# A two-layer attention and fp4 feed-forward kernel on 8 cores: bursts by tile of queries with both parities, block 1's first tile brought forward, layer norm roots on ScalarE, and block 0's feed-forward in a shared PSUM bank

### What does this kernel compute?

```python
x = x + layernorm(attn(layernorm(x)))
x = x + layernorm(ffn(layernorm(x)))

def attn(x):                       # two layers, each with a residual
    x = x + global_latent(rmsnorm(x, norm1_w))   # causal over all 2048 tokens
    x = x + local_gqa(rmsnorm(x, norm2_w))       # causal, window of 64
    return x
# both layers: q, k, v, rope, q and k normalised, softmax(q k / 4) v, then @ wo

def ffn(x):                        # every operand quantised to fp4 in blocks of 16
    h = silu(fp4(x) @ fp4(w_gate).T) * (fp4(x) @ fp4(w_up).T)
    return fp4(h) @ fp4(w_down).T
```

### Which lines change?

A burst now belongs to one tile of 128 queries and holds both parities, 256 columns of each, so that a score matmul has 256 columns in place of 512. Bursts number 52 in place of 55. The sums are kept by tile (`SO`), and a tile's quotients, projection and second-layer projections are steps of their own: the halo of both blocks, block 0's two tiles, and block 1's first and second tile. Block 1's first tile has its fixed bursts, projection and second-layer projections ahead of block 0's local bursts or among the second tile's fixed bursts; only the second tile follows the last global burst. The halo tile of both blocks is one item in place of two half tiles. The weights of gate and up lie in quarters of 176 columns side by side, so that a quarter of both fits in one bank; tiles 0 and 1 take their eight quarters through bank 7, each waiting for the one before. The silu of all four tiles is made of exponential, logarithm and exponential. The reciprocal roots of the layer norms are a logarithm and an exponential on ScalarE in place of three steps on GpSimd, and their subtraction and multiplication are one VectorE step in place of one ScalarE step. VectorE also adds the last residual, and dequantises the last tile's z and h alone, GpSimd those of the first three. The rounding to fp4 is planned step by step and not as one run of seven. The order of all steps (PLAN) is new.

```diff
+HALO = 1
+OWN_TILES = [[0, 3], [2, 4]]
...
-HALF_WIDE = ("own1", "hh", "local1")
...
-FIRST = [(kind, blk, o, u) for u in range(2)
-         for kind, blk, o in (("own", 0, 0), ("own1", 0, 1), ("halo", 0, 0), ("own", 1, 0), ("own1", 1, 1))]
-FLEXES = [[("flex", f, o, u) for u in range(2) for o in range(OWN)] for f in range(SLOTS)]
-HALOS = [("hh", 0, 0, 0)] + [("flexh", f, 0, 0) for f in range(SLOTS)]
-HALOS1 = [("hh", 1, 0, 0)] + [("fixedh", 0, p, 0) for p in range(FIXED // 2)]
-
-PARTS = [(0, 0, FIXED), (1, 0, FIXED // 2), (1, FIXED // 2, FIXED)]
-LOCAL_AFTER = 2
-FIXEDS = [[("fixed", 0, o, u) for o in range(lo, hi)] for u, lo, hi in PARTS]
-LOCAL = [[(kind, blk, o, u) for u in range(2) for kind, o in (("local", 0), ("local1", 1))] for blk in range(2)]
-PAST = FLEXES[0] + HALOS + sum(FLEXES[1:], [])
-GLOBAL = FIRST + PAST + HALOS1 + sum(FIXEDS[:LOCAL_AFTER], []) + LOCAL[0] + sum(FIXEDS[LOCAL_AFTER:], [])
-BURSTS = GLOBAL + LOCAL[1]
+FIRST = [("own", 0, 0, 0), ("halo", 0, 0, 0), ("own", 1, 0, 0), ("own", 0, 1, 0), ("own", 0, 1, 1), ("halo", 0, 1, 0),
+         ("own", 1, 1, 0), ("own", 1, 1, 1)]
+FLEXES = [[("flex", s, o, k) for o in range(OWN) for k in range(OWN)] for s in range(SLOTS)]
+HALOS = [("hh", 0, 0, 0)] + [("flexh", s, 0, 0) for s in range(SLOTS)]
+HALOS1 = [("fixedh", 1, 0, p) for p in range(FIXED // 2)]
+FIXEDS = [[("fixed", 1, o, k) for k in range(FIXED)] for o in range(OWN)]
+LOCAL = [[[("local", blk, o, 0), ("edge", blk, o, 0)] for o in range(OWN)] for blk in range(2)]
+PAST = FLEXES[0] + HALOS + FLEXES[1] + HALOS1 + FLEXES[2]
+GLOBAL = FIRST + PAST + FIXEDS[0] + LOCAL[0][0] + LOCAL[0][1] + FIXEDS[1]
+BURSTS = GLOBAL + LOCAL[1][0] + LOCAL[1][1]
...
+FLEX_CHAINS = [[FLEXES[s][1], FLEXES[s][3]] for s in range(SLOTS)]
+PAST_CHAINS = FLEX_CHAINS[0] + [HALOS[0], HALOS[2], HALOS[3]] + FLEX_CHAINS[1] + [HALOS1[-1]] + FLEX_CHAINS[2]
+LATE_CHAINS = [FIXEDS[0][-1], LOCAL[0][0][1], LOCAL[0][1][1], FIXEDS[1][-1], LOCAL[1][0][1], LOCAL[1][1][1]]
+OWN_CHAINS = [("halo", 0, 0, 0), ("own", 1, 0, 0), ("halo", 0, 1, 0), ("own", 1, 1, 1)]
+CHAINS = OWN_CHAINS + PAST_CHAINS + LATE_CHAINS
 OPENING = [SUMS[0]] + [SUMS[SUMS.index(b) + 1] for b in CHAINS[:-1]]
...
+ITEMS = [None, (0, 0), (0, 1), (1, 0), (1, 1)]
+TOGETHER = 3
+
+PIECES = [(0, None), (1, None)] + ITEMS[1:]
+
+GATES = [(i, [q], [7]) for i in range(2) for q in range(4)] + [(2, [0, 1], [4, 5]), (2, [2, 3], [4, 5]), (3, [0, 1], [0, 1]), (3, [2, 3], [2, 3])]
+
+
+def gates(i):
+
+    return sum(tile <= i for tile, _, _ in GATES)
...
-        SA, SB = sb("SA", [P, 2, BANK]), sb("SB", [P, 2, BANK])
-        SAh, SBh = sb("SAh", [P, BANK // 2]), sb("SBh", [P, BANK // 2])
-        tok, divided, taken = sb("tok", [P, 2, BANK]), sb("divided", [P, BANK]), sb("taken", [P, BANK])
-        inv_tok = sb("inv_tok", [P, 2, BANK // VW])
+
+        SO, SH = [sb("SA", [P, OWN, BANK]), sb("SB", [P, OWN, BANK])], sb("SH", [P, 2, BANK // 2])
...
-        MID_BANK = (7, 7, 7, 0, 1, 2)
-        O_BANK, Z_BANK, DOWN_BANK = (7, 7, 0, 1), (7, 7, 2, 6), (4, 5, 4, 5)
-        GU_BANKS = ((4, 5), (4, 5), (4, 5), (4, 5), (0, 1), (2, 3), (6, 7), (0, 1))
-        TH_BANKS = ((4, 5), (4, 5), (2, 3), (6, 7))
+        MID_BANK = (7, 7, 7, 7, 4)
+        O_BANK, Z_BANK, DOWN_BANK = (7, 7, 5, 0), (7, 7, 5, 1), (7, 7, 4, 0)
+        TH_BANKS = ((7, 7), (7, 7), (4, 5), (2, 3))
+        BLOCK_OF = {own_tile(blk, o): (blk, o) for blk in range(2) for o in range(OWN)}
         FTILE = [own_tile(blk, o) for blk in range(2) for o in range(OWN)]
 
...
                 if kind == "own":
+                    if k == o:
+                        for h in range(KVH):
+                            mm(bank(h), Ib[:], both(tri, 2 * DC), True, False)
+                    for u in range(2):
+                        for h in range(KVH):
+                            at = P * own_tile(a, k)
+                            last = mm(part(h, u, D), kown1[rows(h), u, at:at + P], q1[rows(h), :, base:base + P], k < o)
+                elif kind == "halo":
...
+                elif kind == "fixed":
+                    for u in range(2):
+                        for h in range(KVH):
+                            last = mm(part(h, u, D), kpast[rows(h), u, P * k:P * (k + 1)], q1[rows(h), :, base:base + P], True)
...
                 elif kind == "local":
                     for h in range(KVH):
-                        mm(by_parity(bank(h)[:, 0:2 * (P + WIN)]), Ib[:], both(band, DC), True, False)
-                        mm(by_parity(bank(h)[:, 2 * (P + WIN):BANK]), Ib[:], both(halo_band[a], DC), False, False)
+                        mm(bank(h), Ib[:], both(band, 2 * DC), True, False)
+                    for u in range(2):
+                        for h in range(KVH):
+                            at = P * own_tile(a, o)
+                            last = mm(part(h, u, D), kown2[rows(h), u, at:at + P], q2[rows(h), :, base:base + P], False)
...
             def gate_up(m):
-                i, h = m // 2, m % 2
-                pe.wait_ge(f["zT_out"], i + 1)
-                if m == 0:
-                    pe.wait_ge(exp_done, 2 * LAST_GLOBAL + 2)
-                elif m in (1, 2, 3):
+                i, quarters, banks = GATES[m]
+                pe.wait_ge(f["zT_out"], max(i + 1, 2))
+                if 0 < m < gates(1):
                     pe.wait_ge(f["hid_done"], m)
-                elif m == 4:
+                elif m == gates(1):
+                    pe.wait_ge(own2["k_out"], 2 * len(ITEMS))
+                elif m == gates(1) + 1:
+                    pe.wait_ge(f["hid_done"], m)
+                elif m == gates(2):
                     pe.wait_ge(f["x2_done"], 4)
-                elif m == 7:
-                    pe.wait_ge(f["hid_done"], 5)
-                for n, bank in enumerate(GU_BANKS[m]):
+                for q, bank in zip(quarters, banks):
                     for k in range(DC):
-                        c0 = F * n + HALF * h
-                        last = pe.matmul(PS[:, bank, 0:HALF], zT[i % 2][:, k, :], wgu[:, k, c0:c0 + HALF], start=(k == 0), stop=(k == DC - 1))
+                        last = pe.matmul(PS[:, bank, 0:2 * QUARTER], zT[i % 2][:, k, :], wgu[:, k, 2 * QUARTER * q:2 * QUARTER * (q + 1)],
+                                         start=(k == 0), stop=(k == DC - 1))
                 last.then_inc(f["gu_mm"], 1)
...
-            def normalise(s, i, dst, src, done):
-                act.wait_ge(frs_done[s], i + 1)
-                act.activation(dst, src, ACT.Identity, scale=factor[s][:, i:i + 1], bias=summand[s][:, i:i + 1]).then_inc(done, 1)
-
-            def res_step(i):
-                after(act, f["x3_done"], i - 1)
-                normalise(0, i, res[i % 2], x1[:, FTILE[i], :], f["res_done"])
-
-            def z_step(i):
-                after(act, f["zx_done"], i - 1)
-                normalise(1, i, z[i % 2], xb[:, FTILE[i], :], f["z_done"])
+            def froot(s):
+                def step(i):
+                    act.wait_ge(fmv_done[s], i + 1)
+                    act.wait_ge(cleared, 3)
+                    act.activation(factor[s][:, i:i + 1], fmv[s][:, i, 1:2], ACT.Ln, bias=eps[:, 0:1]).then_inc(fln_done[s], 1)
+                    act.wait_ge(fln_done[s], i + 1)
+                    act.activation(factor[s][:, i:i + 1], factor[s][:, i:i + 1], ACT.Exp, scale=-0.5).then_inc(frs_done[s], 1)
+                return step
...
             def gate(m):
-                i, h = m // 2, m % 2
-                dst, src = sg[i % 2][:, HALF * h:HALF * (h + 1)], PS[:, GU_BANKS[m][0], 0:HALF]
+                i, quarters, banks = GATES[m]
+                n, b = len(quarters), banks[0]
+                dst = sg[i % 2][:, QUARTER * quarters[0]:QUARTER * (quarters[-1] + 1)]
                 act.wait_ge(f["gu_mm"], m + 1)
                 after(act, f["hx_done"], i - 1)
-                if i >= OWN:
-                    act.activation(dst, src, ACT.Silu).then_inc(f["gate_done"], 1)
-                    return
-                act.activation(dst, src, ACT.Exp, scale=-1.0).then_inc(f["sig_parts"], 1)
+                act.activation(dst.rearrange("p (n c) -> p n c", n=n), PS[:, b:b + n, 0:QUARTER], ACT.Exp, scale=-1.0).then_inc(f["sig_parts"], 1)
                 act.wait_ge(f["sig_parts"], 2 * m + 1)
                 act.activation(dst, dst, ACT.Ln, bias=1.0).then_inc(f["sig_parts"], 1)
                 act.wait_ge(f["sig_parts"], 2 * m + 2)
                 act.activation(dst, dst, ACT.Exp, scale=-1.0).then_inc(f["gate_done"], 1)
 
-            def hT_copies(i):
...
+            def quotients(tok_, w, ratios, dst, done):
+
+                cut = lambda a: a.rearrange("p (u n k) -> p u n k", u=2, k=VW)
+                inv = inv_tok[:, 0:w // VW].rearrange("p (u n) -> p u n", u=2)
+                chain.link(v.reciprocal(inv, cut(tok_)[:, :, :, HD]))
+                chain.link(v.tensor_tensor(ratios[:, 0:w // 2].rearrange("p (n u d) -> p u n d", u=2, d=HD), cut(tok_)[:, :, :, 0:HD],
```

(96 more changed lines are left out.)

840 lines of the change are left out of this document (396 added, 444 removed), and 3 rows, old and new, of the table sums.

### What does the profiler show before the change?

How to read it: one execution, slowest core, us unless ns; L and a number is a source line. 1 busy time by engine, 2 the same in 40 slices (tenths; PEclk the granted TensorE clock), 3 DMA queues, 4 the chain that set the end, 5 groups by cost and what they waited for, 6 DMA issues and landing times.

```text
span 308.9 us, 5552 instructions; the slowest of 8 cores (298.5 to 308.9 us)
## 1 busy us (share of the span) xinstructions
PE 236.4 (77%) x1691; PEld 110.4 (36%) x1691; DVE 179.0 (58%) x406; ACT 152.1 (49%) x258; POOL 111.1 (36%) x161
## 2 busy tenths in 40 slices
PE   0387769997887687899998999789479753399592
PEld 0234325542224211452322343255224432166461
DVE  0447786569898899753063113237833667776930
ACT  0216424575466756687888768635345141341121
POOL 2297972335655455501031000015431125331224
PEclk9999576998699999999999999959679795789599
DMA  6993016000000000000000000000000000000000
GB/s 159 302 338 110 2 20 262 1 2 2 0 0 4 1 1 2 2 2 1 2 1 0 3 2 0 2 0 0 1 2 1 0 0 2 1 0 0 18 17 34
DMA packets 4491, 10.03 MB, mean 32 GB/s; under 512 B 432, under 2 KB 2160, under 8 KB 4336
## 3 DMA queue, kind: packets, MB, share of 16 engines
q1 hardware_dynamic: 3968, 9.33, 9.6%
q10 hardware_dynamic: 496, 0.36, 0.4%
HBM read 9.17 MB, written 0.52 MB: 31 GB/s over the span
## 4 chain that ended last, share of the span: by engine, by line
PE 57%; DVE 16%; issue 10%; ACT 8%; POOL 3%; DMA 3%; DVEq 1%; POOLq 0%; ACTq 0%; SPq 0%
PE PS L587 19%; PE PS L650 12%; PE PS L804 5%; ACT probs L896 5%; PE PS L822 3%; PE PS L533 3%; DMA xb<-in_xb 3%; PE PS L753 3%; PE PS L731 3%; PE PS L506 3%; DVE ARENA L221 2%; PE PS L556 1%; DVE ARENA L215 1%; DVE taken L1092 1%; DVE SB L1112 1%
## 5 line engine op out<-in xcount | busy, mean ns | idle before, releaser
L896 ACT ACTIVATE probs<-PS 128x1024 f32<-128x1024 f32 (+1 forms) x110 | 98.1, 944 | 46.6 <-PE PS L587 46.1
L650 PE MATMUL PS<-probs,vals 128*32 128x512 f32 (+5 forms) x544 | 60.1, 528 | 8.9 <-DVE taken L1092 4.1
L804 PE MATMUL PS<-wgu,ARENA 128*128 128x352 f32 x64 | 25.8, 562 | 8.9 <-DVE ARENA L1276 8.0
L650 PEld LDWEIGHTS PS<-probs,vals 128*32 128x32 f32 (+1 forms) x544 | 12.0, 110 | 43.6 <-issue 41.8
L235 POOL TENSOR_TENSOR ARENA<-ARENA 128x528 f32<-128x528 f32 (+2 forms) x14 | 17.1, 1224 | 23.6 <-DVE ARENA L227 22.4
L587 PE MATMUL PS<-q,kpast 32*128 32x128 f32 (+1 forms) x256 | 22.9, 460 | 2.6 <-ACT probs L896 2.3
L587 PE MATMUL PS<-qsel,kpast 32*128 32x512 f32 (+1 forms) x192 | 18.2, 480 | 6.1 <-ACT probs L896 6.0
L804 PEld LDWEIGHTS PS<-wgu,ARENA 128*128 128x128 f32 x64 | 14.6, 238 | 19.0 <-issue 15.2
L587 PE MATMUL PS<-maskb,Ib 128*128 128x256 bf16 (+1 forms) x88 | 14.3, 298 | 7.2 <-ACT probs L896 3.4
L227 POOL TENSOR_TENSOR ARENA<-ARENA 128x528 f32<-128x528 f32 x8 | 10.5, 1309 | 23.8 <-DVE ARENA L226 23.8
L1406 POOL TENSOR_SCALAR small<-small 128x1 f32<-128x1 f32 (+1 forms) x6 | 1.1, 189 | 49.0 <-ACT unit L901 49.0
(11 more groups left out here) (155 smaller groups left out, 412.1 us busy)
## 6 DMA issues: line engine op xcount, KB each, us to landing
ARENA<-in_xkT SPq DMA_DIRECT2D x3, 512.0 KB, 11.6
ARENA<-in_xk SPq DMA_DIRECT2D x3, 512.0 KB, 12.7
ARENA<-in_w_gu SPq DMA_DIRECT2D x1, 1408.0 KB, 7.8
ARENA<-in_w_dn SPq DMA_DIRECT2D x1, 704.0 KB, 9.1
ARENA<-in_xbT SPq DMA_DIRECT2D x1, 640.0 KB, 6.1
xb<-in_xb SPq DMA_DIRECT2D x1, 640.0 KB, 8.8
out<-xb SPq DMA_DIRECT2D x4, 128.0 KB, 1.7
w<-in_l_wqkv SPq DMA_DIRECT2D x1, 384.0 KB, 10.7
```

Source lines behind the costliest of these rows:

```text
L650: return pe.matmul(dst, lhs, rhs, start=start, stop=stop, skip_group_check=True)
L804: last = pe.matmul(PS[:, bank, 0:HALF], zT[i % 2][:, k, :], wgu[:, k, c0:c0 + HALF], start=(k == 0), stop=(k == DC - 1))
L896: act.activation(probs[:, n % PBUFS, 2 * side:2 * side + 2, 0:w], PS[:, b:b + 2, 0:w], ACT.Exp, scale=SCALE).then_inc(exp_done, 1)
```

### What were the times without the change?

| what | value |
|---|---|
| device time, median of 2 runs | 309.13 us (307.74 to 310.52) |
| profiled execution | 310.9 us, span of its slowest core 308.9 us |
| spans of the 8 cores | 298.5 to 308.9 us |
| TensorE (PE) busy | 236.4 us, 77% of the span |
| VectorE (DVE) busy | 179.0 us, 58% |
| ScalarE (ACT) busy | 152.1 us, 49% |
| GpSimd (POOL) busy | 111.1 us, 36% |
| chain of waits | PE 57%, DVE 16%, issue 10%, ACT 8% |

### What did the forecast say?

TensorE was taken to bound the global bursts, dependencies the time behind them. The sum: 309 less 13, less 4, plus 5, plus 2, less 2, plus 3 gives 300 us, between 290 and 311; chance 0.54 for over 2% faster.

### Faster or slower?

The kernel now needs 5.1% less time.

The changed kernel takes 294.85 us, median of 11 runs (292.57 to 296.12); the kernel before, in the same comparison, 310.54 us. The ratio is 0.9488, 95% interval 0.9453 to 0.9523, so the change takes 5.1% off, 15.7 us. In some executions, of any of these kernels, the cores of one die (0 to 3 or 4 to 7) are granted a lower clock and the time is a few per cent longer; times and ratios here leave them out.

What follows compares the result with a forecast made beforehand.

Steps and rivals of the forecast that it cites:

- third part: Ahead of 203 us: plus 5 us projections, plus 2 narrow score matmuls, less 2 fewer bursts, plus 3 waits.
- the stretch behind the last local sums falls from 66 to 53 us: From 242.8 us to the span's end: block 0's gate and up matmuls, half of 25.8 us, leave it.
- the stage between the last global burst and the last local sums shrinks only from 40 to 36 us: From 203.2 to 242.8 us: 36 us in place of 40, since it now holds block 0's feed-forward.
- 5 for the first tile's projections: Ahead of 203 us: block 1's first tile brings some 5 us of matmuls into a stretch with little room.
- 2 for narrow score matmuls: Some 30 global bursts: 1.21 us each with narrow matmuls against 1.14 with wide, about 2 us more.
- less 2 for fewer bursts: Ahead of 203 us: three bursts and their exponentials fall away, giving 2 us back.
- 3 for waits: 3 us more for waits in the new fixed order.
- each norm is shorter, some 2 us of the end: Last tile's three norms in a row each lose a 0.55 us GpSimd power: about 2 us, mostly inside the 13.
- it ends slower if the eight quarters through one bank hold up TensorE: Quarters' round trips through ScalarE and VectorE: eight extra waits of some 2 us give 316 us; chance of slower 0.18.

### Why was the prediction right, and where its sum was not?

The forecast was 300 us, between 290 and 311, and faster; it became 294.85 us, ratio 0.9488. Direction and range held. The sum behind it took 9 us off where 15.7 us went. It had the right signs for the last stages, but the wrong size for both of them, and its third part, the stretch ahead of the last global burst, came near the measured figure for other reasons than it gave. That this part did not spoil the forecast is luck.

**The main cause.** A tile's scores against one tile of keys are a burst; a fixed burst is one of block 1's against past keys. Block 1's first tile passes through the second layer ahead of the last global bursts, so that one tile and not two has its chain of projection, norms, rotation and turn behind them. With block 0's feed-forward filling the waits, the stage from the last global exponential to block 1's last local one fell from 42.3 to 30.2 us, and the stretch from the last local sums to the last matmul from 59.6 to 51.8 us. With that tile alone put back behind the last global burst, they took 41.8 and 58.8 us, and the kernel 1.035 times the time before. These two stages give 19.9 us. That is not the tile's share alone: the changed norms put back took 3.6 us of the second stage too, and the parts are not additive. The second cause is the opening: the past bursts end 8.9 us sooner, at 126.7 us in place of 135.6. With only the bursts placed about 6 us later in the order against the projection of the past keys and the rounding of the weights they ended at 133.7 us, and the kernel took 303.4 us, 8.5 us above the changed one. Against both stands a new cost of 14.8 us in the stage between, which has twenty bursts.

**Step: the stretch behind the last local sums falls from 66 to 53 us, by the 13 us of block 0's gate and up matmuls.** To the end of the span it fell from 65.6 to 56.7 us in the median of the cores, by 8.9 us, and by 7.8 us of that up to the last matmul. The term counts all 32 of block 0's gate and up matmuls, half of 64, out of the stretch. Only 16 left it: in the kernel before eight of the 64 already stood ahead of the last local sums, and in the changed kernel 24 do. The rest of the 64, behind the last local sums, on one core before (from 242.8 us) and changed (from 232 us):

```profile
L804 PE MATMUL PS<-wgu,ARENA 128*128 128x352 f32 x56 | 23.2, 575 | 8.9 <-DVE ARENA L1276 8.0 <-ACT ARENA L955 0.8
```

```profile
L832 PE MATMUL PS<-wgu,ARENA 128*128 128x352 f32 x40 | 15.1, 531 | 3.2 <-DVE ARENA L1305 2.5 <-ACT ARENA L985 0.8
```

That is 8.1 us less of them, near what the stretch lost. The prediction had read the 25.8 us from a list that begins at 235 us, while the stretch begins at 242.8 us. With all of block 0's matmuls put behind the last local sums, in pairs of banks, the stretch to the last matmul grew by 21 us. TensorE was busy some 14 us longer there and idle some 8 us longer, and it waited 16.7 us for the products that free the banks. What these matmuls cost depends on what stands between them.

**Step: the stage between the last global burst and the last local sums shrinks only from 40 to 36 us, since it takes in block 0's feed-forward.** From the last global exponential to the last local sums it shrank by 12.8 us, from 44.9 to 32.1. This term was the most undersized. The gate and up matmuls cost little there and fell mostly into waits: with all 24 out of the stage, 9.7 us of work, it took 29.3 us in place of 32.1. What shortened it is that one tile and not two has its chain there, since with two the part up to the last local exponential took 41.8 us again in place of 30.2. The rows of one core, from 200 to 240 us, before and changed (busy, then PEld, DVE, ACT, POOL, granted clock):

```profile
200.00:240.00 40.00, 30.45 (x181) 15.32 (x181) 21.59 (x63) 17.74 (x40) 13.27 (x28) 0.81 0.00 1
```

```profile
200.00:240.00 40.00, 29.91 (x186) 15.46 (x185) 23.95 (x66) 19.39 (x50) 8.21 (x10) 0.96 0.00 1
```

The busy time is the same 30 us, but the granted clock is 0.96 in place of 0.81, so that TensorE could do more in the same busy time. I had taken the clock of the kernel before for given.

**Step: 8 us are lost ahead of the last global burst, 5 for the first tile's projections, 2 for narrow score matmuls, less 2 for fewer bursts, 3 for waits.** The last global burst came 5.9 us later, which looks like a hit. It is not one, as this is 8.9 us gained and 14.8 us lost. The sum had no term for the 8.9 us by which the past bursts end sooner, but for the 2 us of three bursts fewer, which lie in those stages. Narrow score matmuls cost nothing: a fixed burst takes 1.15 us with 16 instructions of 256 columns, 1.14 us with 8 of 512; the 1.21 us from which I took their price is a burst of 32 instructions. The stage that lost 14.8 us, on one core of the kernel before and of the changed one:

```profile
134.50:192.80 58.30, 55.24 (x439) 18.61 (x439) 16.01 (x44) 45.97 (x70) 6.17 (x10) 1.00 0.01 2
```

```profile
127.80:201.00 73.20, 64.37 (x568) 30.52 (x561) 36.32 (x100) 49.85 (x85) 12.33 (x21) 0.93 0.01 2
```

TensorE is busy 9.1 us longer and idle 5.8 us longer (8.83 us against 3.06). The work is mostly that of projections, read on the same core: those of the first layer's output, 4 matmuls and 1.1 us before, are now 16 and 5.1 us; those of the second layer's queries, keys and values went from 4.6 to 6.2 us; and the second layer's output of block 0, 2.3 us, was not in the stage before.

```profile
L731 PE MATMUL PS<-wo,mix 128*64 128x256 f32 x4 | 1.1, 392 | 0.0
```

```profile
L755 PE MATMUL PS<-wo,mix 128*128 128x256 f32 x16 | 5.1, 461 | 0.0
```

Of this block 1's first tile has 4.0 us: with it put back behind the last global burst TensorE was busy 60.3 us in the stage. So the 5 us of its projections were about right as work. But they fill a wait: the stage took 73.4 us without them and 73.1 us with them. The 3 us for waits were 5.8 us of added idle time, and most of the idle time lies in a bare chain. In the changed order only eight bursts stand between the past bursts and block 0's local bursts, twelve before, and block 0's tiles are not through the second layer when the eight are done. The chain of waits of one core of the changed kernel:

```profile
148.00 1.92 PE PS L755 x8
149.92 1.85 PE PS L676 x16
151.78 0.60 PE PS L762 x4
...
153.19 1.54 PE PS L773 x4
...
157.63 0.47 DVE rot L478
...
159.68 0.32 ACT inv_q L956
...
160.99 0.62 DVE kown L1250 x2
161.75 0.89 PE PS L788 x3
...
163.94 3.44 PE PS L614 x13
```

From the projection at 148.0 us to the first local scores at 163.9 us TensorE has little beside this chain; it is busy 11.2 of 18 us, at a granted clock of 0.82, so that 6.8 of the stage's 8.8 idle us are here. With four more fixed bursts ahead of the local ones it was busy 15.3 us at 1.00, and the stage fell by 6.0 us, to 67.1 us. So 6.0 of the 14.8 us are shown to hang on the order of the bursts against this chain, and in part even these only moved on: 8 of 15 matmuls that turn weights left the stage with them. The other 8.8 us go with the longer work of TensorE, and no run takes that apart. I had not followed the order of bursts against block 0's chain, only that of block 1's.

**Step: each norm is shorter, some 2 us of the end.** By its pieces the size was about right, and the share in the gain small; but I had put most of the 2 us inside the 13 us, which the matmuls alone made up. The last norm of the kernel before, from the power on GpSimd to the end of the normalisation, and ahead of them the addition of the tile before:

```profile
303.06 0.72 POOL xb L1434
...
304.25 0.56 POOL ARENA L1424
...
304.97 0.28 POOL ARENA L1425
...
305.33 0.57 ACT ARENA L942
```

and of the changed kernel:

```profile
289.64 0.30 ACT ARENA L976
...
290.03 0.21 ACT ARENA L978
...
290.41 0.56 DVE ARENA L1266
...
291.06 0.43 DVE xb L1323
```

That is 1.65 us from the power to the end of the normalisation against 1.33 us from the logarithm, with one more step of 0.20 us ahead on GpSimd, and 0.29 us less for the addition. The stretch behind the last matmul fell from 6.0 to 4.9 us. Put into the kernel before, with its order kept and with the three steps of silu, this part gave the same 1.1 us there and nothing in the whole (ratio 1.0077, 1.0044 to 1.0111); taken out of the changed kernel it cost 3%. Why it costs 3% there is only partly seen: 3.6 us lie between the last local sums and the last matmul, 1.4 us behind that, 4.0 us in the two stages ahead where the norms of earlier tiles lie, and 1.7 us ahead of any norm.

**Step: it ends slower if the eight quarters through one bank hold up TensorE.** On the slowest core of the changed kernel TensorE waited 4.2 us for VectorE between quarters from 200 to 232 us, not the 16 us of eight waits of 2 us.

Left open: a fair price of the early feed-forward of block 0 by itself, since every variant with it put back also had an order that was not laid out for it; the share of each kind of work in the 8.8 us; and how much of the opening's gain a burst of 256 queries could have had with the same order.

### What carries over to other kernels?

When the last items of a pipeline have a long chain, take one of them through it while there is still other work, and look at where the filler comes from: here the new order that shortened the end moved work into an earlier stage and left a chain bare there, and that stage took back 14.8 of the 30.6 us gained in the others. A stage's length must be judged with the order of its fillers. Counting matmuls in or out of a stretch missed by 4 us one way and by 9 us the other, and it has to start from those that really lie in the stretch, counted between its two ends. To undo one part of a kernel whose order is fixed does not give its share, as the undone kernel pays for an order that was not laid out for it; the stages have to be read one by one.

### What did the runs show of the hardware that was not expected?

The clock fell in a stretch of waits. On one core of the changed kernel TensorE was busy 11.2 of 18 us between 148 and 166 us and its granted clock averaged 0.82 there, between the levels of 1.2 and 2.4 GHz (0.75 to 0.89 over the eight cores); with four bursts more in the stretch and TensorE busy 15.3 us it was 1.00. Between 200 and 240 us seven of the cores of the changed kernel were granted 0.96 to 1.00 and spanned 287.3 to 289.7 us; the eighth, granted 0.85 there with the same instructions, spanned 293.5 us. By the Trainium skill, "TensorE: Matmul & The Clock Gate", section "HAM oscillation — how this bites in real kernels", waits between groups of matmuls let the gate throttle again and the next group starts at the lower clock. The trace agrees, with 0.82 in the bare stretch and 1.00 in the filled one.

Logarithm and exponential alternate on ScalarE without a new table load. The kernel before loads a table twice, the second time ahead of the first silu; the changed kernel, and the kernel before with the norms and the silu changed, load it once. The second load of the kernel before, and the only one of the changed kernel:

```profile
L963 ACT ACT_TABLE_LOAD x1 | 1.3, 1283 | 5.0 <-PE PS L804 5.0
```

```profile
L877 ACT ACT_TABLE_LOAD x1 | 1.3, 1283 | 9.8 <-PE PS L509 9.8
```

By the Trainium skill, "ScalarE: Activation LUTs", section "Table sets: the hidden batching unit", ln followed by exp needs one load, as one set holds both. The trace agrees: one load of 1283 ns in the changed kernel, for 24 roots' steps and 36 gate steps among 104 softmax exponentials.

Splitting a score matmul of 512 columns and 32 rows into two of 256 was free on this path: 128 instructions of 512 columns took 18.2 us in the kernel before, 256 of 256 columns 18.3 us in the changed one.

```profile
L587 PE MATMUL PS<-q,kpast 32*128 32x512 f32 x128 | 18.2, 638 | 1.2 <-ACT probs L896 0.9
```

```profile
L614 PE MATMUL PS<-q,kpast 32*128 32x256 f32 x256 | 18.3, 399 | 0.9 <-ACT probs L928 0.5 <-issue 0.2
```
